# Node stage of a graph network: transposes two blocks ahead of the product, first expert rows gathered inside the stage

### What is the reference?

```
x = x + gnn(layernorm(x))          # 6250 nodes x 256, 200000 edges sorted by receiver
    # Q, K, V = layernorm(x) @ W_qkv.T + b_qkv, 8 heads of 32
    # per receiver: sums of exp(att) * V[sender] over its edges, divided by the sum of exp(att)
    # out = (sums / denominators) @ W_ff.T + b_ff
x = x + ffn(layernorm(x))          # 8 experts 256 -> 512 -> 256, top 2 of each node
    # logits = xn @ Wr + br ; weights = softmax of the top two
    # y = sum over the two experts of weight * (gelu(xn @ W1[e] + b1[e]) @ W2[e] + b2[e])
```

### Which lines change?

VectorE normalizes three blocks ahead instead of two (four buffers instead of three), in its loop still behind `node_rows`. TensorE's transposes go two blocks ahead instead of one and stand in front of the product instead of behind it. The inverses of the denominators are taken for seven blocks at a time inside the loop. The buffer of the experts' rows and its zeroing move to the node stage, which gathers the first two halves as soon as the nodes' numbers are placed; these are placed ahead of the weights' part. In the prepare stage the seven semaphores of the K and V stores become four.

```diff
@@ VectorE, node stage
                 def normalized(n):
-                    if n >= 3:
-                        dve.wait_ge(s["o_tp"], n - 2)
+                    if n >= 4:
+                        dve.wait_ge(s["o_tp"], n - 3)
...
-                inverses(0, 4)
+                inverses(0, 7)
                 normalized(0)
                 normalized(1)
+                normalized(2)
                 dve.memset(eps2[:, :], EPS * EPS).then_inc(made, 1)
-                inverses(4, BLOCKS)
                 for n in range(END):
                     if n < BLOCKS:
                         node_rows(n)
-                    if n + 2 < BLOCKS:
-                        normalized(n + 2)
+                    if n % 7 == 2 and n + 5 < BLOCKS:
+                        inverses(n + 5, n + 12)
+                    if n + 3 < BLOCKS:
+                        normalized(n + 3)
                     if n < BLOCKS:
                         moments(n)
                         aggregate(n)
@@ ScalarE, node stage
                 copy_outputs(0)
+                copy_outputs(1)
                 for n in range(END):
-                    if n + 1 < BLOCKS:
-                        copy_outputs(n + 1)
+                    if n + 2 < BLOCKS:
+                        copy_outputs(n + 2)
@@ TensorE, node stage
                 turn_outputs(0)
+                turn_outputs(1)
                 for n in range(END):
+                    if n + 2 < BLOCKS:
+                        turn_outputs(n + 2)
                     if n < BLOCKS:
                         project(n)
-                    if n + 1 < BLOCKS:
-                        turn_outputs(n + 1)
@@ GpSimd, node stage
+                pool.memset(core.rows[:, :, :], 0.0).then_inc(zeroed, 1)
...
+                last_node = pool.to_reg(ROWS - 1)
+                pool.wait_ge(zeroed, 1)
+                pool.wait_ge(ids_placed, 1)
+                pool.wait_ge(z_landed, 1)
+                for half in range(2):
+                    pool.indirect_dma_start(core.rows[:, half, :], None, d["z_table"],
+                                            bass.IndirectOffsetOnAxis(ap=core.places[:, half, 0:1], axis=0),
+                                            bounds_check=last_node, oob_is_err=False).then_inc(core.rows_in, 16)
@@ GpSimd, experts stage
-                pool.memset(rows[:, :, :], 0.0).then_inc(zeroed, 1)
-                pool.wait_ge(zeroed, 1)
...
-                for T in range(PAIRS + 3):
+                for T in range(1, PAIRS + 3):
                     if T <= PAIRS:
                         gather(T)
```

More of the change, by code:

```diff
@@ L192, in phase_prepare @@
         x_in = [core.sem(f"p_x_in{i}") for i in range(3)]
-        kv_out = [core.sem(f"p_kv_out{j}") for j in range(SB)]
+        kv_out = [core.sem(f"p_kv_out{j}") for j in range((SB + 1) // 2)]
         names = ("stats", "mv", "std", "rstd", "xh", "tp", "xhT", "qkvp", "qkv", "x_logits")
@@ L291, in _ @@
                     sp.wait_ge(s["qkv"], n + 1)
-                    sp.dma_start(d["kv_table"][n * P:(n + 1) * P, :], kv[:, n % SB, :]).then_inc(kv_out[n % SB], 16)
+                    sp.dma_start(d["kv_table"][n * P:(n + 1) * P, :], kv[:, n % SB, :]).then_inc(kv_out[n % SB // 2], 16)
                     if n == 4:
@@ L303, in _ @@
                 sp.wait_ge(small_in, 16 * SMALL)
-                for j in range(SB):
-                    sp.wait_ge(kv_out[j], 16 * ST)
+                for j in range((SB + 1) // 2):
+                    sp.wait_ge(kv_out[j], (16 if 2 * j == SB - 1 else 32) * ST)
             @block.vector
@@ L343, in biased @@
                     if n >= SB:
-                        dve.wait_ge(kv_out[n % SB], 16 * (n // SB))
+                        dve.wait_ge(kv_out[n % SB // 2], (16 if n % SB == SB - 1 else 32) * (n // SB))
                     if n == 0:
@@ L1095, in phase_node @@
         sums = sb("n_sums", [P, BLOCKS, HEADS], F32)
-        o = sb("n_o", [P, 3, D], F32)
-        oT = sb("n_oT", [P, 3, KC, P], F32)
+        o = sb("n_o", [P, 4, D], F32)
+        oT = sb("n_oT", [P, 4, KC, P], F32)
         stats = sb("n_stats", [P, BLOCKS, 6], F32)
@@ L1155, in phase_node @@
             "o", "o_tp", "oT", "bias", "yp", "y1", "stats", "mv", "std", "rstd", "shift", "z")}
-        iotas, made = core.sem("n_iotas"), core.sem("n_made")
+        iotas, made, zeroed, ids_placed, z_landed = (core.sem("n_" + n) for n in (
+            "iotas", "made", "zeroed", "ids_placed", "z_landed"))
         chosen_done, pos_done, placed, last_done, count_done, source_done = (
@@ L1206, in _ @@
                         load_expert(sp, core, d, 0 if n == 28 else 1)
-                sp.wait_ge(out_out, 16 * BLOCKS)
                 for i in range(ZSLOTS // 2):
                     sp.wait_ge(z_out[i], 16 * (len(range(2 * i, BLOCKS, ZSLOTS)) + len(range(2 * i + 1, BLOCKS, ZSLOTS))))
+                sp.sem_inc(z_landed, 1)
+                sp.wait_ge(out_out, 16 * BLOCKS)
             @block.gpsimd
@@ L1250, in normalized @@
                 def normalized(n):
-                    if n >= 3:
-                        dve.wait_ge(s["o_tp"], n - 2)
-                    dve.tensor_tensor(o[:, n % 3, :].rearrange("p (h k) -> p h k", k=DH),
+                    if n >= 4:
+                        dve.wait_ge(s["o_tp"], n - 3)
+                    dve.tensor_tensor(o[:, n % 4, :].rearrange("p (h k) -> p h k", k=DH),
                                       y_at(n).rearrange("p (h k) -> p h k", k=DH),
@@ L1369, in fill_places @@
                     dve.tensor_copy(ids[:, :], taken[:, :, 0]).then_inc(ids_done, 1)
+                    dve.wait_ge(ids_tp, 1)
+                    dve.tensor_copy(core.places[:, :, 0], id_ps[:, 0:PLACES]).then_inc(ids_placed, 1)
                     dve.wait_ge(gaps_tp, 1)
@@ L1373, in fill_places @@
                     dve.tensor_tensor(lead[:, 2, :], lead[:, 0, :], lead[:, 1, :], ALU.min).then_inc(lead_done, 1)
-                    dve.wait_ge(ids_tp, 1)
-                    dve.tensor_copy(core.places[:, :, 0], id_ps[:, 0:PLACES])
                     then(dve.tensor_scalar(lead[:, 4, :], lead[:, 0, :], 0.0, None, ALU.is_le))
@@ L1410, in copy_outputs @@
                     act.wait_ge(s["o_tp"], n + 1)
-                    if n >= 3:
-                        act.wait_ge(s["yp"], n - 2)
-                    act.copy(oT[:, n % 3, :, :], o_tp[n % 2][:, 0:2 * P].rearrange("p (k e) -> p k e", k=KC)
+                    if n >= 4:
+                        act.wait_ge(s["yp"], n - 3)
+                    act.copy(oT[:, n % 4, :, :], o_tp[n % 2][:, 0:2 * P].rearrange("p (k e) -> p k e", k=KC)
                              ).then_inc(s["oT"], 1)
@@ L1455, in turn_outputs @@
                     for k in range(KC):
-                        mm = pe.transpose(o_tp[n % 2][:, k * P:(k + 1) * P], o[:, n % 3, k * P:(k + 1) * P],
+                        mm = pe.transpose(o_tp[n % 2][:, k * P:(k + 1) * P], o[:, n % 4, k * P:(k + 1) * P],
                                           core.ident[:, :])
@@ L1464, in project @@
                     for k in range(KC):
-                        mm = pe.matmul(yp[n % 2][:, 0:W], oT[:, n % 3, k, :], core.wffT[:, k, :], start=False,
+                        mm = pe.matmul(yp[n % 2][:, 0:W], oT[:, n % 4, k, :], core.wffT[:, k, :], start=False,
                                        stop=(k == KC - 1), skip_group_check=True)
@@ L1487, in _ @@
                 pe.matmul(pos_ps[0][:, 128:128 + EXPERTS], ones[:, :], carry[:, :], start=True, stop=True).then_inc(count_done, 1)
+                pe.wait_ge(ids_done, 1)
+                pe.transpose(id_ps[:, 0:PLACES], ids[:, :], core.ident[0:PLACES, 0:PLACES]).then_inc(ids_tp, 1)
                 pe.wait_ge(gaps_done, 1)
                 pe.transpose(o_tp[0][:, 0:PLACES], gaps[:, :], core.ident[0:PLACES, 0:PLACES]).then_inc(gaps_tp, 1)
-                pe.wait_ge(ids_done, 1)
-                pe.transpose(id_ps[:, 0:PLACES], ids[:, :], core.ident[0:PLACES, 0:PLACES]).then_inc(ids_tp, 1)
 def phase_experts(nc, core, d):
@@ L1498, in phase_experts @@
         places = core.places
-        rows = sb("e_rows", [P, 2, D], F32)
+        rows = core.rows
         xnT = sb("e_xnT", [P, KC, PAIR], F32)
@@ L1505, in phase_experts @@
         yp = [ps(f"e_yp{i}", [P, 512], F32) for i in range(2)]
-        zeroed, tp_done, xnT_done, hp_done, gelu_done, yp_done, y_done, added = (
-            core.sem("e_" + n) for n in ("zeroed", "tp", "xnT", "hp", "gelu", "yp", "y", "added"))
+        tp_done, xnT_done, hp_done, gelu_done, yp_done, y_done, added = (
+            core.sem("e_" + n) for n in ("tp", "xnT", "hp", "gelu", "yp", "y", "added"))
         yp_used = core.sem("e_yp_used")
-        rows_in = core.sem("e_rows_in")
+        rows_in = core.rows_in
         with nc.Block() as block:
@@ L1665, in build @@
         core.places = sb("places", [P, PLACES, 2], I32)
+        core.rows = sb("e_rows", [P, 2, D], F32)
+        core.rows_in = core.sem("e_rows_in")
```

### What did one profiled run look like?

The page is one execution under the profiler, slowest core; times in us unless marked ns, Lnnn a source line. Parts: engine busy times, 40 slices in busy tenths (PEclk is TensorE's granted clock), DMA queues, the critical chain, the costliest instruction groups (busy, mean ns, idle before and its releaser), DMA issues. The chain is left out here.

```text
span 2980.3 us, 52781 instructions
## 1 busy us (share of the span) xinstructions
PE 2613.3 (88%) x12050; PEld 2004.4 (67%) x12050; DVE 2315.6 (78%) x5298; ACT 1955.9 (66%) x6002; POOL 2008.9 (67%) x2023
## 2 busy tenths in 40 slices
PE   8979999998999899999889989999997663699998
PEld 4547766766667677667667666666765442588887
DVE  7858999999899899999999999999996474233333
ACT  1138888888888788888888888888885232222222
POOL 2047777777777777777777777777774056477776
PEclk9989999999999999999999999999997576899999
DMA  5567777777777777777777777777777175544442
GB/s 174 105 201 213 213 213 212 214 213 212 215 213 213 213 213 212 213 214 212 213 213 214 213 213 212 212 214 213 212 214 131 51 148 105 131 68 68 65 67 38
DMA packets 241331, 529.27 MB, mean 178 GB/s; under 512 B 63826, under 2 KB 122052, under 8 KB 240805
## 3 DMA queue, kind: packets, MB, share of 16 engines
q0 software_dynamic: 158576, 464.36, 57.7%
q1 hardware_dynamic: 75813, 54.89, 7.9%
q10 hardware_dynamic: 6672, 6.95, 0.8%
HBM read 485.79 MB, written 43.90 MB: 178 GB/s over the span
## 5 line engine op out<-in xcount | busy, mean ns | idle before, releaser
L794 POOL DMA_INDIRECT a_kv_ring<-kv_table,a_meta x1664 | 1595.0, 959 | 625.8 <-issue 452.6
L941 PE MATMUL a_total<-a_kv_ring,a_onehot 128*128 128x264 f32 x3328 | 950.7, 409 | 142.4 <-DVE a_total L888 127.8
L925 PE MATMUL a_q_edge<-acc,a_onehotT 128*128 x3328 | 900.5, 394 | 43.1 <-DVE a_prod L810 28.4
L941 PEld LDWEIGHTS a_total<-a_kv_ring,a_onehot 128*128 128x128 f32 x3328 | 579.9, 194 | 269.8 <-DVE a_kv_ring L876 149.8
L925 PEld LDWEIGHTS a_q_edge<-acc,a_onehotT 128*128 128x128 f32 x3328 | 590.7, 192 | 244.6 <-issue 180.3
L810 DVE TENSOR_TENSOR a_prod<-a_q_edge,a_kv_ring 128x512 f32<-128x512 f32 x832 | 567.3, 682 | 175.2 <-DVE a_att L819 81.0
L876 DVE TENSOR_TENSOR a_kv_ring<-a_p,a_kv_ring 128x512 f32<-128x512 f32 x832 | 563.0, 678 | 26.0 <-ACT a_p L1053 25.7
L1012 ACT ACTIVATE a_onehot<-iota_bf,a_meta 128x128 f32<-128x128 bf16 x1664 | 576.0, 402 | 10.6 <-DMA a_meta<-meta_table 10.6
L1031 ACT COPY acc<-a_total 128x264 f32 x832 | 314.7, 378 | 381.4 <-PE a_total L941 341.9
L819 DVE TENSOR_REDUCE a_att<-a_prod 128x16 f32<-128x512 f32 x832 | 557.8, 670 | 0.4
L1022 ACT ACTIVATE a_onehot<-a_onehot,ones 128x256 f32<-128x256 f32 x832 | 434.3, 522 | 0.1
(11 more groups left out here) (279 smaller groups left out, 2116.5 us busy)
## 6 DMA issues: line engine op xcount, KB each, us to landing
a_kv_ring<-kv_table,a_meta POOLq DMA_INDIRECT x1664, 3.8
kv_table<-p_kv SPq DMA_DIRECT2D x49, 256.0 KB, 2.4
w<-in_W SPq DMA_DIRECT2D x16, 512.0 KB, 4.9
a_begins<-begins_table SPq DMA_DIRECT2D x104, 64.5 KB
n_x<-in_x SPq DMA_DIRECT2D x49, 128.0 KB, 5.5
out<-acc SPq DMA_DIRECT2D x49, 128.0 KB
z_table<-n_z SPq DMA_DIRECT2D x49, 128.0 KB, 5.8
p_x_t<-in_x ACTq DMA_DIRECT2D x6, 896.0 KB, 6.7
```

The costliest lines, as they stand in the source:

```text
L794: pool.indirect_dma_start(kv_ring[:, 2 * slot + u, :], None, d["kv_table"], bass.IndirectOffsetOnAxis(ap=meta[:, c, 2 * n + u:2 * n + u + ...
L925: mm = pe.matmul(q_edge[(c * STEPS + s) % 3][:, u * D:(u + 1) * D], onehotT[:, s % 2, u, :], core.acc[:, bass.ds(blk * W + (W + HEADS), D) ...
L941: mm = pe.matmul(total[:, 0:W], onehot[:, slot, u, :], kv_ring[:, 2 * slot + u, D - HEADS:2 * D], start=False, stop=True, skip_group_check ...
```

### How long did it take before?

| what | value |
|---|---|
| time, median of 3 runs | 2978.31 us (2977.51 to 2981.5) |
| profiled execution, its own time | 2982.14 us |
| its span | 2980.3 us |
| PE / DVE / ACT / POOL busy, share of the span | 88% / 78% / 66% / 67% |
| node loop, about 2356 to 2498 us | 142 us: PE busy 90.86, DVE 102.39, ACT 55.31 us |
| experts stage, from about 2546 us | to the end of the span |

### Faster or slower?

The kernel now needs 1.8% more time.

The changed kernel took 3031.83 us (median of 4, 3031.5 to 3034.9) against 2978.28 us before: 1.0181 times as long, 95% interval 1.0168 to 1.0194, or 53.5 us slower. The forecast was 3018 us, 2990 to 3040.

The account below looks back on a forecast made before the run. The prediction took the round of work handed between TensorE and VectorE to set the pace. Its terms, +26 round, +6 gates, +4 inverses, +10 clock and -6 gather, summed to +40: 3018 us, range 2990 to 3040, slower 0.87.

Parts of the forecast that it names:

- this dependence: Node loop: transposes of block n+2, now before product n, need VectorE's step n-1, behind its addition of product n-1.
- strongest rival: Node loop: VectorE's three-block lead keeps transposes fed; loop and gather together save some 25 us, 2953 us; faster 0.08.
- The round: Node loop: product, addition with normalization, transposes in sequence; 2.5 us at the higher clock, 3.6 at the lower, 0.6 more.
- The clock: Node loop: TensorE about 77% busy once cold, so fewer warm blocks expected: +10 us.
- the wait: Node loop: the longer round over some 43 blocks outside the six gates: +26 us.
- the gates: Six gates inside the node loop, each hiding one product instead of two, about 1 us each: +6 us.
- the inverses: Node loop: the seven-block inverses stand inside the round: +4 us.
- the loop's +46 us: Node loop: the forecast's +26 for the round, +6 gates, +4 inverses and +10 clock.
- the end of the attention: Sign for the clock: that stretch, with TensorE 68% busy, stayed at a clock of 0.50.
- The early gather: Start of the experts: first gather runs before the stage, so transposes start near 2546.5 instead of 2552.37: -6 us.

### Why was the prediction right on the direction and, partly by luck, near on the size?

**The main cause** of the 53.5 us is that TensorE's transposes of block n+2 were put in front of product n while VectorE normalizes that block only behind its addition of product n-1. TensorE waits for VectorE in every round: 56.3 us of waiting in the node loop, which went from 141.1 to 191.2 us and kept TensorE at the lower clock. This is shown: with the transposes behind the product again and all else as changed, the loop took 122.7 us and the kernel 2967.5 us; with the order kept and VectorE one block further ahead, 122.2 and 2968.3 us. The prediction read this dependence from the two program orders, and it held. Its strongest rival, that VectorE's lead of three blocks keeps the transposes fed, did not hold with this order; one block more was needed.

The Trainium skill, "TensorE: Matmul & The Clock Gate", section "Step-by-step: what each phase is for", says that the "MATMULs themselves stay in program order" and that only weight loads are pulled ahead. The trace agrees: a product whose operand had been copied by 2360.91 us started only at 2366.95, behind transposes of a later block that had waited 0.92 us for VectorE.

**The round was sized too long.** The prediction added up a round from product, addition with normalization, and transposes, one behind the other: 2.5 us at the higher clock and 3.6 at the lower, 0.6 above the rounds of before. Measured were 2.31 and 3.37, 0.47 and 0.37 above. The transposes overlap the start of the product that follows them (0.69 us of transposes from 2366.47, the product from 2366.95), and that product took 1.97 us where the sum had the 2.12 us of the rows of before.

**The clock was sized far too small; this is the step that failed most.** The prediction gave it +10 us, for somewhat fewer blocks at the higher clock. In fact 30 of the 49 products ran wholly at the higher clock before (1.13 or 1.16 us each), and 2 in the changed kernel (1.06 us). At 1.06 us a round (3.37 less 2.31) these 28 rounds make an estimated 30 us. An experiment agrees: with an idle product, whose result nobody reads, filling TensorE's wait in each round, the granted clock of the loop rose from 0.53 to 0.86 and the loop fell from 191.2 to 158.4 us. So 33 us came back, with the dependence on VectorE still in place. What was left above the 141.1 us of before was 17 us, where the sum had 36 for the wait, the gates (the picks of the experts) and the inverses together. So it is luck that the loop's +46 us of the forecast and its +50 measured are so close: two errors offset each other. The prediction had a row that pointed to the larger cost: the end of the attention, with TensorE 68% busy, had stayed at 0.50. The new round, with 0.92 us idle of 3.37, stayed there too.

The Trainium skill, "TensorE: Matmul & The Clock Gate", section "A second HAM failure mode: psum-queue depth-cycling", tells of a kernel whose TensorE "micro-idles between MM groups" often enough to lose the full clock at times. The traces here go the same way and further: with 0.92 us of idleness a round the loop's mean grant was 0.53.

**The inverses** cost about the 4 us that were forecast. VectorE takes them for seven blocks at a time, between addition and normalization, in six rounds of the loop. In one of these they took 0.79 us (2361.84 to 2362.63), and in all six the transposes waited 1.71 us where most others waited 0.92: 4.7 us together. Their price and that of the gates (forecast: 6 us) were not measured by a run of their own.

**The early gather was to bring 6 us and brought none.** The prediction took the first instruction of the experts stage as the time at which the stage could start anyway. That time was itself set by GpSimd's drain at the end of the node stage, which ended 8.2 us after its last indirect DMA was issued; the moved gather is a later indirect DMA and moves the drain with it (8.3 us after). With the gather part alone the kernel took 2982.8 us, 1.0011 times that of before (1.0002 to 1.0021), and the experts' first transposes came 15.7 instead of 15.3 us after the gather of the table. At the kernel's very end the drain grew from 3.15 to 7.48 us, in the changed kernel as in that run; this was not foreseen, and its cause is open (two more gathers in the experts stage made it 4.54 us).

### What carries over to other kernels?

When work is moved ahead in one engine's list, write down for each block which step of the other engine it now waits for. A lead of three blocks is worth nothing where the order of calls puts the consumer right behind the very product that releases the producer; here one more buffer or two swapped calls opened the round. Where a new wait leaves TensorE idle in every round, price the round at both clock levels from rows at each, and count the whole stage at the lower one as a case of its own; here the clock was 33 us of the loop's 50. Before moving a GpSimd transfer ahead of a stage's end, see which engine's drain ends the stage.

### What did the runs show of the hardware that was not expected?

More work made the loop faster: an idle product of 0.54 us in each round cut the round from 3.37 us to 2.25 us, as the granted clock of the loop rose from 0.53 to 0.86; at the higher clock the round had taken 2.31 us without it. And GpSimd's drain ended 8.2 to 8.3 us after the last indirect DMA of the node stage was issued, in the three kernels whose rows are shown, and the other engines started the next stage only then. In the kernel before VectorE had worked until 2.0 us before that end, in the changed kernel until 7.9 us before it; the timeline counts the drain as idle time of GpSimd.
